# Router strips turned on TensorE and summed on VectorE, with reordered first and last steps, in an attention and expert layer

## What was changed

`route` transposes the four 128x128 parts of the strips instead of multiplying them with a 0/1 matrix, and `choose` adds the four partial scores straight from the bank with one reduction; the matrix and its load are gone. In slots 0 to 2 the second side of the queries goes to ps_out. In the last three attention steps the output products go to several banks. At the start, mean and deviation are worked out in two halves of two batches, ScalarE normalises batches 0 and 1 and VectorE 2 and 3, the identity has a semaphore of its own, and the fourth weight tile of pair 0 is split ahead of slot 0.

```diff
             def choose(g):
-                nc.vector.tensor_copy(logits[:], ps_rows[:, 0:GB * E].rearrange("p (b e) -> p b e", b=GB)).then_inc(logits_taken, 1)
+                parts = ps_rows[:, :].rearrange("p (b k j) -> p b j k", b=GB, k=KT)
+                nc.vector.tensor_reduce(logits[:], parts[:, :, 0:E], AXX, ALU.add).then_inc(logits_taken, 1)
...
             def route(g):
                 pe.wait_ge(strips_taken, g + 1)
                 for b in range(GB):
-                    last = nc.tensor.matmul(ps_rows[:, b * E:(b + 1) * E], strips[:, b * S:(b + 1) * S], strip_sum[:],
-                                            start=True, stop=True)
+                    last = nc.tensor.transpose(ps_rows[:, b * P:(b + 1) * P], strips[:, b * S:(b + 1) * S], ident[:])
                 last.then_inc(logits_done, 1)
...
+        def query_bank(t, side):
+            return ps_out if side == 1 and t.n < 3 else ps_q
+
+        def out_bank(n, b):
+            if n < STEPS:
+                return ps_out
+            if n == STEPS:
+                return (ps_out, ps_big[0], ps_out, ps_big[1])[b]
+            if n == STEPS + 1:
+                return (ps_out, ps_big[0], ps_big[2], ps_big[1])[b]
+            return (ps_out, ps_big[0], ps_big[2], ps_s[0])[b]
...
             def query(t, side):
                 if side == 0:
                     at_least(pe, q_r_ready, t.n - 1)
+                elif t.n >= 3:
+                    pe.wait_ge(q_lo_done, 2 * t.n + 1)
                 else:
-                    pe.wait_ge(q_lo_done, 2 * t.n + 1)
+                    at_least(pe, q_lo_done, 2 * t.n)
...
             def keys(t):
-                pe.wait_ge(q_lo_done, 2 * t.n + (2 if t.runs(0) else 0))
+                pe.wait_ge(q_lo_done, 2 * t.n + (0 if not t.runs(0) else 1 if t.n < 3 else 2))
...
             def out_product(t, b):
-                at_least(pe, acc_added, GB * m + b)
+                if t.n < STEPS:
+                    if t.n == 3 and b == 0:
+                        pe.wait_ge(q_lo_done, 2 * t.n)
+                    at_least(pe, acc_added, GB * m + b)
+                elif t.n == STEPS:
+                    if b == 1:
+                        pe.wait_ge(rope_done, 2 * QT * STEPS - 1)
+                    pe.wait_ge(acc_added, GB * m + (0, 0, 1, 1)[b])
+                elif t.n == STEPS + 1:
+                    if b == 2:
+                        pe.wait_ge(rope_done, 2 * QT * STEPS)
+                    pe.wait_ge(acc_added, GB * (m - 1) + (3, 3, 3, 4)[b])
+                else:
+                    pe.wait_ge(acc_added, GB * (m - 1) + b + 1)
...
             def up(u):
                 if u < 2:
                     pe.wait_ge(q_r_ready, STEPS)
                     pe.wait_ge(rope_done, 2 * QT * STEPS)
+                    pe.wait_ge(acc_added, GB * (STEPS - 1) + (0, 3)[u])
...
         # GpSimd, ahead of the slots and in slot 0
-                if t.splits(0):
+                if t.splits(0) and t.n > 0:
                     split_lo(t.p, 3)
...
-            deviations(0)
+            first_deviations(0)
+            first_deviations(1)
             pool.wait_ge(xn_ready, 2)
-            for i in range(3):
+            for i in range(4):
                 split_lo(0, i)
-            pool.wait_ge(consts_loaded, 48)
+            pool.wait_ge(consts_loaded, 32)
...
         # ScalarE, ahead of the slots (and splits(0) in its slot as above)
-            for i in range(2):
-                split_hi(0, i)
-            for b in range(2, GB):
-                first_x_norm(b)
-            for b in range(GB):
-                x_hi(0, b, (ps_rows, ps_s[0], ps_s[1], ps_out)[b])
-            split_hi(0, 2)
+            for b in range(2):
+                first_x_norm(b)
+            split_hi(0, 0)
+            for b in range(2):
+                x_hi(0, b, (ps_rows, ps_s[0], ps_s[1], ps_out)[b])
+            split_hi(0, 1)
+            for b in range(2, GB):
+                x_hi(0, b, (ps_rows, ps_s[0], ps_s[1], ps_out)[b])
+            split_hi(0, 2)
+            split_hi(0, 3)
...
         # VectorE, ahead of the slots
-            for b in range(GB):
+            for b in range(2):
                 row_stats(0, b)
-            group_moments(0)
-            shift_of(0)
-            for b in range(2):
-                row_norm(0, b)
+            first_moments(0)
+            row_stats(0, 2)
+            first_shift_of()
+            row_stats(0, 3)
+            first_moments(1)
+            for b in range(2, GB):
+                row_norm(b)
...
         # TensorE, ahead of the slots
-            pe.wait_ge(consts_loaded, 48)
+            pe.wait_ge(ident_loaded, 16)
```

More of the change, by code:

```diff
@@ L67, in units_before, with layer_block @@
     return E * max(0, n - SLOTS)
-def layer_block(nc, x, x_turned, ctx_rows, ctx_turned, wq, kcq, qr, kr, kc_kv, wo, rope_q, rope_kv, rope_kv_t, ident_in, router_in, strip_sum_in, w13, w2, before_in,
+def layer_block(nc, x, x_turned, ctx_rows, ctx_turned, wq, kcq, qr, kr, kc_kv, wo, rope_q, rope_kv, rope_kv_t, ident_in, router_in, w13, w2, before_in,
                 wq_split, kcq_split, v_split, attended, w13_b, w2_b, turned_rows, weight_rows, scale_rows, out):
@@ L141, in layer_block @@
         wo_raw = sb_at("wo_raw", [P, 2, D], fp32, y_cast_at)
-        router, strip_sum, before = sb("router", [P, KT, STRIP]), sb("strip_sum", [P, E]), sb("before", [P, E, E])
+        router, before = sb("router", [P, KT, STRIP]), sb("before", [P, E, E])
         strips = sb("strips", [P, GB * S])
@@ L175, in layer_block @@
         ps_down = (ps_s[0], ps_s[1], ps_out)
-        consts_loaded, x_loaded, kv_loaded = sem("consts_loaded"), sem("x_loaded"), sem("kv_loaded")
+        def query_bank(t, side):
[8 more added lines that the diff above has]
+            return (ps_out, ps_big[0], ps_big[2], ps_s[0])[b]
+        ident_loaded, consts_loaded, x_loaded, kv_loaded = sem("ident_loaded"), sem("consts_loaded"), sem("x_loaded"), sem("kv_loaded")
         first_x_loaded = [sem(f"first_x_loaded{b}") for b in range(GB)]
@@ L204, in layer_block @@
         shift_ready, xn_shifted = sem("shift_ready"), sem("xn_shifted")
+        first_part, first_var, first_rstd, first_shift = sem("first_part"), sem("first_var"), sem("first_rstd"), sem("first_shift")
         x_t_loaded, scales_stored, scales_loaded, scales_taken, x_scaled, x_normed, x_rest_done = (
@@ L371, in store_scales @@
             def store_scales(g):
-                sp.wait_ge(shift_ready, g + 1)
+                sp.wait_ge(shift_ready, g)
                 sp.dma_start(scale_rows[g].rearrange("(s n) -> s n", s=S), scales[:].rearrange("p t b -> p (t b)")).then_inc(scales_stored, 16)
@@ L492, in _ @@
                 sp.dma_start(wq_raw[:, side, 1], wq[side]).then_inc(wq_loaded[side], 16)
-            sp.dma_start(ident[:], ident_in).then_inc(consts_loaded, 16)
+            sp.dma_start(ident[:], ident_in).then_inc(ident_loaded, 16)
             for side in range(2):
@@ L509, in _ @@
             sp.dma_start(router[:], router_in).then_inc(moe_loaded, 16)
-            sp.dma_start(strip_sum[:], strip_sum_in).then_inc(moe_loaded, 16)
             sp.dma_start(before[:], before_in).then_inc(moe_loaded, 16)
@@ L522, in deviations @@
             def deviations(g):
-                pool.wait_ge(var_done, g + 1)
+                pool.wait_ge(var_done, g)
                 at_least(pool, scales_stored, 16 * (g - 1))
@@ L535, in rotate_turned, with first_deviations @@
                 nc.gpsimd.tensor_tensor(kvt[:, 0], kvt[:, 0], kvt[:, 1], ALU.add).then_inc(kvt_roped, 1)
+            def first_deviations(half):
+                pool.wait_ge(first_var, half + 1)
+                rows = slice(2 * half, 2 * half + 2)
+                nc.gpsimd.tensor_tensor(rstd[:, rows], var_eps[:, rows, 0], minus_half[:, rows], ALU.pow).then_inc(first_rstd, 1)
             def scale_x(g, k):
@@ L706, in first_x_norm @@
             def first_x_norm(b):
-                act.wait_ge(shift_ready, 1)
+                act.wait_ge(first_shift, 1)
                 nc.scalar.activation(xn[:, b], xn[:, b], ACT.Identity, bias=shift[:, b:b + 1], scale=rstd[:, b:b + 1]).then_inc(xn_shifted, 1)
@@ L770, in take_q @@
                 at_least(act, big_done, 2 * QT * (t.n - 1) + QT * (side + 1))
-                nc.scalar.activation(q_hi[:, side], ps_q[:], ACT.Copy).then_inc(q_hi_done, 1)
+                nc.scalar.activation(q_hi[:, side], query_bank(t, side)[:], ACT.Copy).then_inc(q_hi_done, 1)
             def exponentials(t, side):
@@ L803, in slot @@
                     take_q(t, 0)
-                if t.splits(0):
+                if t.splits(0) and n > 0:
                     split_hi(p, 3)
@@ L870, in group_moments, with first_moments, first_shift_of, row_norm @@
                 dve.wait_ge(stats_done, GB * (g + 1))
-                moments_of(nc, dve, stats, halves, mean, spread, var_eps, moment_part, var_done, g)
-            def row_norm(g, b):
-                dve.wait_ge(rstd_done, g + 1)
```

(59 more changed lines are left out.)

## The program it belongs to

```python
# x: (64, 128, 512) fp32, ctx_512: (64, 128, 128) fp32
x = x + xattn(layernorm(x), ctx_512)     # 16 heads, K=128, DC=128, DQ=384, R=64
x = x + ffn(layernorm(x))                # 8 experts, top 2

# xattn, for every head h
q = hidden @ Wq[h].T                     # 512 -> 128
q_big = rope(q @ w_kc_q[h])              # 128 -> 384
q_r = q_big @ W_qr[h]                    # 384 -> 64
k_r = rope(kv_c) @ W_kr[h]               # 128 -> 64
attn = softmax(q_r @ k_r.T)
ctx = (attn @ rope(kv_c)) @ w_kc_kv[h].T
out += ctx @ Wo[:, h].T

# ffn
expert_scores = x_flat @ router_w.T      # 512 -> 8, this is what the strips hold
top, selected = top_k(expert_scores, 2)
top = softmax(top)
out += top[e] * ((silu(x @ w1[e]) * (x @ w3[e])) @ w2[e])   # bf16
```

## The kernel as it stood

| | |
|---|---|
| median of 3 runs | 3303.26 us (3303.15 to 3303.71) |
| profiled execution, its own time | 3303.91 us |
| its span | 3302.1 us |
| TensorE busy | 3262.7 us, 99% |
| VectorE busy | 2489.3 us, 75% |
| ScalarE busy | 1265.5 us, 38% |
| GpSimd busy | 1843.9 us, 56% |
| chain that ended last, TensorE's share | 95% |
| mean granted clock of TensorE | 0.997 |

### Its profile

One profiled execution on the slowest core, in us unless ns is written; L12 is line 12 of the kernel. 1 busy time (PEld: TensorE's weight loads), 2 busy tenths in 40 slices (PEclk: granted clock), 3 DMA queues, 4 the chain that ended last, 5 costly groups with the idle time before them and its releaser, 6 DMA issues.

```text
span 3302.1 us, 47055 instructions
## 1 busy us (share of the span) xinstructions
PE 3262.7 (99%) x17056; PEld 2369.2 (72%) x17088; DVE 2489.3 (75%) x4454; ACT 1265.5 (38%) x3588; POOL 1843.9 (56%) x1547
## 2 busy tenths in 40 slices
PE   7999999999999999999999999999999999989999
PEld 4777777777777777777777777777777777764444
DVE  5778878787878878787878788787878787764443
ACT  3443434434343434343443434343433434342322
POOL 6755646464655555474646565564646464435444
PEclk8999999999999999999999999999999999999999
DMA  6557554545445454645454554535454544447664
GB/s 248 192 198 209 155 203 136 189 154 178 160 165 174 156 187 136 202 141 194 145 184 159 166 169 162 183 132 202 143 199 137 185 159 145 152 166 264 222 228 163
DMA packets 182407, 581.47 MB, mean 176 GB/s; under 512 B 18977, under 2 KB 33313, under 8 KB 161441
## 3 DMA queue, kind: packets, MB, share of 16 engines
q1 hardware_dynamic: 179872, 575.31, 51.1%
q0 software_dynamic: 2304, 3.15, 0.7%
HBM read 516.20 MB, written 68.48 MB: 177 GB/s over the span
## 4 chain that ended last, share of the span: by engine, by line
PE 95%; DVE 1%; DMA 1%; POOL 1%; ACT 1%; SPq 0%; issue 0%; POOLq 0%
PE ps_q L1245 10%; PE ps_q L1161 8%; PE ps_q L1162 8%; PE ps_q L1163 8%; PE ps_out L1161 7%; PE ps_out L1163 7%; PE ps_out L1162 7%; PE ps_big L1161 5%; PE ps_big L1162 5%; PE ps_big L1163 5%; PE ps_big L1375 5%; PE ps_s L1262 4%; PE ps_s L1269 3%; PE ps_s L1161 2%; PE ps_s L1389 2%; PE ps_s L1163 2%
## 5 line engine op out<-in xcount | busy, mean ns | idle before, releaser
L598 POOL TENSOR_TENSOR rot<-rot,turned 128x512 f32<-128x512 f32 x768 | 979.9, 1290 | 1134.9 <-DVE turned L1070 978.4
L1034 DVE TENSOR_TENSOR acc<-ps_out,acc 128x512 f32<-128x512 f32 x512 | 354.0, 691 | 175.3 <-PE ps_out L1163 161.9
L771 ACT ACTIVATE q_hi<-ps_q 128x512 fp32r<-128x512 f32 x256 | 153.1, 598 | 759.0 <-PE ps_q L1163 759.0
L776 ACT ACTIVATE probs<-ps_s,neg_max 128x128 f32<-128x128 f32 x1024 | 360.5, 370 | 176.7 <-DVE neg_max L1038 176.7
L1161 PE MATMUL ps_out<-v_ring,ctx_hi 128*128 128x512 f32 x1024 | 412.6, 403 | 7.6 <-DVE acc L1034 5.1
L1161 PE MATMUL ps_q<-xt_hi,wq_ring 128*128 128x512 f32 x1024 | 400.3, 391 | 5.0 <-DVE q_lo L1013 3.5
L1163 PE MATMUL ps_out<-v_ring,ctx_lo 128*128 128x512 f32 x1024 | 400.3, 391 | 0.0
L1162 PE MATMUL ps_out<-v_ring,ctx_hi 128*128 128x512 f32 x1024 | 399.8, 390 | 0.0
L1162 PE MATMUL ps_q<-xt_lo,wq_ring 128*128 128x512 f32 x1024 | 399.6, 390 | 0.0
L1163 PE MATMUL ps_q<-xt_hi,wq_ring 128*128 128x512 f32 x1024 | 399.3, 390 | 0.0
L1013 DVE TENSOR_TENSOR q_lo<-ps_q,q_hi 128x512 fp32r<-128x512 f32 x256 | 177.1, 692 | 266.5 <-ACT q_hi L771 266.5
(11 more groups left out here) (145 smaller groups left out, 6568.5 us busy)
## 6 DMA issues: line engine op xcount, KB each, us to landing
wq_ring<-wq_split SPq DMA_DIRECT2D x240, 512.0 KB, 3.3
v_ring<-v_split SPq DMA_DIRECT2D x120, 1024.0 KB, 4.8
kcq_ring<-kcq_split SPq DMA_DIRECT2D x240, 384.0 KB, 3.0
wide<-weight_rows SPq DMA_DIRECT2D x16, 2048.0 KB, 8.7
acc<-x_dram SPq DMA_DIRECT2D x32, 512.0 KB, 4.0
attended<-acc SPq DMA_DIRECT2D x32, 512.0 KB, 5.1
y<-attended SPq DMA_DIRECT2D x16, 1024.0 KB, 6.1
kept<-attended SPq DMA_DIRECT2D x16, 1024.0 KB, 11.5
```

The source lines that it names most:

```text
L598: nc.gpsimd.tensor_tensor(rot[:, at, j], rot[:, at, j], turned[:, j], ALU.add).then_inc(rot_sum, 1)
L776: last = nc.scalar.activation(probs[:, side, b], ps_s[side][:, b * P:(b + 1) * P], ACT.Exp, bias=neg_max[:, side, b:b + 1], accum_out=row_ ...
L1034: nc.vector.tensor_tensor(acc[:, b], ps_out[:], acc[:, b], ALU.add).then_inc(acc_added, 1)
```

## Expected

The prediction took TensorE to bound the kernel nearly everywhere the change acts, busy 3262.7 of 3302.1 us. Router 7.7, start 8 and last attention steps 2 sum to 17.7 us less: 3285.5 us, between 3279 and 3292.

## On the chip

About level: a run takes 0.31% less time than it did.

| | before | after |
|---|---|---|
| median | 3301.87 us (7 runs, 3300.47 to 3303.71) | 3292.16 us (7 runs, 3289.61 to 3293.85) |
| profiled execution, its own time | 3303.91 us | 3293.85 us |
| its span | 3302.1 us | 3292.1 us |
| TensorE busy | 3262.7 us | 3254.2 us |
| VectorE busy | 2489.3 us | 2490.4 us |

The ratio is 0.9969, with a 95% interval from 0.996 to 0.9979: 9.7 us less. Here the repeated executions of one kernel spread over 3 to 4 us (over 6.4 us in a later series of 20 of the kernel before), and both profiled executions are slower than or as slow as all the repeated ones of their kernel; so the stages are compared by landmarks inside the traces, and the totals by medians.

What follows compares the result with a forecast made beforehand.

Steps and rivals of the forecast that it cites:

- Router, 7.7 us from 0.48 us for each of 16 groups: Router step: eight matmul records holding TensorE 0.91 us become four turns of 0.43 us, freeing 7.7 us in all.
- VectorE's longer sum costs nothing: Router step: VectorE's sum from the bank replaces a 0.18 us copy, may take 0.1 us more; counted as nothing.
- Start, 8 us: Opening: first product about 2.5 us earlier, waits for q_lo and kcq_ring gone; half credited plus 1 us clock, 8 us.
- the removed waits of 9.6 us: Opening: TensorE's waits for q_lo (6.1 us) and kcq_ring (3.5 us) go, with the first product's 2.5 us in the sum.
- GpSimd, the transfers and VectorE as the next to set the pace: Opening, behind the removed waits: these soon set the pace again, so only half of 9.6 us is credited.
- Low-clock time, 1 us back: Opening: 1 us credited for TensorE's low-clock time, inside the start's 8 us.
- Last attention steps, 2 us: Last attention steps: output products wait for acc, 5.1 us in seven waits; more banks take away some, counted 2 us.
- a load of the expert rows: Last attention steps: a following load of these rows can take back part of what more banks gain; no separate size.

Runs made afterwards that it cites:

- a variant with the same two waits: The changed kernel with kvt_lo of group 0 put behind the rope products of slot 0 on VectorE: 3289.63 us (4 runs), ratio 0.9959.

## Afterwards

### Why the prediction found the direction and gave twice the gain

The main cause of the measured 9.7 us is the router step. Put into the kernel before by itself, it took 3293.4 us against 3301.8, 8.4 us less. TensorE is busy 99% of the time, so each of the 16 router steps gives its whole saving to the end: 0.91 us for eight matmul records became 0.41 us for four turns. The last attention steps give 2.8 us by the trace; with them and the router step, but the old opening, the kernel took 3290.6 us against 3302.4, 11.8 us less. The reordered opening gives nothing: by itself it took 3302.9 us against 3302.4.

- *Router, 7.7 us from 0.48 us for each of 16 groups: right.* The traces give 0.50 us for one step and 6.9 + 0.5 us for the 14 and 2 groups, 7.4 us; the run with this step alone gives 8.4 us, with an interval from 4.6 to 11.6. The price came from other turns of the same shape in the trace of the kernel before, eight in 0.87 us.
- *VectorE's longer sum costs nothing: right.* The reduction took 278 ns for the copy's 181, and from 110 to 2890 us TensorE waited 2.0 us in all, none of it for the logits.
- *Start, 8 us: wrong, and this is the step that failed.* The prediction moved the first product forward by 2.5 us, which happened (it went from 16.14 to 13.26 us), and credited it, half of the removed waits of 9.6 us and 1 us of clock, 8.3 us counted as 8. But the scores of slot 3, the first landmark behind the opening, stand at 83.28 us after and 83.11 us before, and the new opening alone changed the total by 0.5 us, with an interval from 2.6 us less to 3.3 us more. The prediction had named GpSimd, the transfers and VectorE as the next to set the pace and discounted by half; the whole term should have gone, as TensorE was not what set the opening's pace. Its removed waits were slack that came back as other waits, 7.5 us for VectorE's rope products, which stood behind a remainder of the context, which stood behind a transfer. That transfer was issued 1.9 us earlier and landed at the same 25.9 us, with the DMA engines full from 16 to 25 us. With 2.5 MB moved out of its way it landed 3.3 us earlier, and the kernel still took 3292.0 us, since further weight loads, each issued only when the last split of its tile is stored, came next in the chain. That the chain of weight loads and splits paces the opening is read from the chains of waits of the traces; no run shortened that chain as a whole. Whether the new opening even costs 1 or 2 us is open: with the old one put back the changed kernel was 11.8 us below the kernel before and not 9.7, inside the scatter. One trace each could not have told: three traces of the old opening's code, with other parts changed behind it, have the scores of slot 3 at 83.11, 80.87 and 78.96 us, in part because TensorE ran at other clocks from 65 to 75 us (twelve equal products took 4.52, 3.94 and 2.79 us).
- *Low-clock time, 1 us back: wrong.* A TensorE that runs ahead stands longer afterwards: it was busy 2.5 of 10 us from 25 to 35 us (6.5 before), and the granted clock was 0.53 and 0.78 in the two 5 us stretches from 30 to 40 us (0.50 and 0.81 before), so nothing was won there. From 65 to 75 us it was 0.79 and 0.53 (0.50 and 0.56 before), but in the first five of these TensorE was busy only 2.06 us (4.25 before).
- *Last attention steps, 2 us: more banks pay, as predicted, but the size was small and what takes part back is another thing.* From the scores of slot 128 to the first expert product the time fell from 39.8 to 37.0 us. The banks took away the 5.1 us of waits for acc. The prediction named a load of the expert rows as what might take part back; TensorE waited for no such load there. It waited 2.9 us for GpSimd's probabilities in place of 0.2, and 1.7 us went to half clock behind the first two of these waits. Of four traces with these steps, the one without the half clock took 35.3 us.

Worked out again with what was measured, 7.4 + 0 + 2.8 us is 10.2 us, and the medians show 9.7. That the terms forecast for the router and the last steps, 7.7 and 2 us, add up to just 9.7 is chance. The time lies 0.16 us above the upper end of the range, which had no case in which the opening gave nothing. The gain misses by more: the range began at a gain of 11.2 us from the 3303.2 us that the forecast started from, and the kernel before took 3301.9 us beside the changed one.

By the Trainium skill, TensorE: Matmul & The Clock Gate, section "Part 4: PE-mode transpose", a turn is a single matmul with the identity and takes about 275 ns inside a kernel, a figure that stands there beside one for bf16; the trace after the change agrees for its fp32 turns, with 273 ns for each of the 64 turns and one record a turn. The pace that counts here is read from the starts, 0.10 us a turn.

### What to carry to other kernels

A saving on the engine that is busy 99% of the time reaches the end in full, and its price is best read from the starts of the same instruction elsewhere in the trace. In an opening, ask where the first landmark behind it is and which transfers and splits land just ahead of it; here the removed waits of the engine that idles there came back as others and gained nothing, and a shorter chain of loads and splits is what no run has tried. Before a gain of a few microseconds is credited to an opening, compare several executions of the same code: here three differed by 4.2 us at slot 3. A median of the whole kernel with the opening alone changed settled what the traces could not.

### What the runs showed of the hardware

- An fp32 product of 8 columns against a 128x128 stationary tile is two matmul records with two weight loads, and costs more TensorE time (0.91 us for four) than a turn of the whole 128x128 tile (0.41 us for four).
- A transfer of 512 KB issued at 20.81 us into full DMA engines took 5.2 us, and issued at 18.90 us took 7.0 us: both landed at 25.9 to 26.0 us, so an earlier issue gained nothing. With 2.5 MB less ahead and the issue at 18.91 us, it landed by 22.6 us, 3.7 us after its issue.
- The granted clock does not follow the same waits each time. Behind waits of 1.79 and 0.34 us, twelve products took 4.49 us in the changed kernel and 2.80 us in a variant with the same two waits; the score-to-score time of slots 128 to 129 was 18.9 us in three traces of kernels with these waits and 17.3 us in the fourth.
